# Moving two layer norms between engines in the first stage of a fused two-layer MetaFormer kernel

## The diff under test

The first norm's root and shift are written as two rows of 512 to DRAM and read back spread over the partitions; VectorE then multiplies x by the one and adds the other, channel-major, and ScalarE applies tanh in one operation of 512 columns. The turn back is gone. The second norm's mean and variance go from VectorE's statistics to ScalarE: four passes that sum, four that square, over pieces of 128. VectorE's product with the rows now writes a plain tile `scaled`; ScalarE copies it transposed into `wx`, and VectorE takes the statistics from `scaled` one step later. x is loaded eight tiles ahead rather than five; the turns of x read it with a stride. Two chunks of stage B are loaded before the last steps rather than four, and five rather than three after them. Elsewhere semaphores are reused with an offset.

Cut to the core:

```diff
 # tensor_a, step c
-                if has(1):
-                    wait(pe, z_ready, r, c + 1)
-                    wait(pe, basis_ready, r, c - 1, per=DEG, sub=1)
-                    wait(pe, z2_ready, r, c - 1)
-                    turn(p_z[(c + 1) % 2], z_tm[:, (c + 1) % 2, :], z_turned)
...
 # scalar_a, step c
                 if has(1):
                     k = (c + 1) % 2
-                    wait(act, z_turned, r, c + 1)
+                    wait(act, z_ready, r, c + 1)
                     wait(act, conv_done, r, c - 1)
-                    act.activation(z2[:, k, :], p_z[k], ACT.Square).then_inc(z2_ready, 1)
+                    act.activation(z2[:, k, :], z[:, k, :], ACT.Square).then_inc(z2_ready, 1)
                     wait(act, z2_ready, r, c + 1)
                     act.activation(basis[:, k, 0, :], z2[:, k, :], ACT.Exp, scale=-0.5 * Z_SCALE ** 2)\
                        .then_inc(gauss_ready, 1)
                 if has(2):
                     k = c % 2
-                    wait(act, shift_ready, r, c + 2)
-                    wait(act, z_turned, r, c)
-                    normalise(z_tm[:, k, :], ACT.Tanh, p_x[k], rstd[:, k, :], shift[:, k, :], z_ready)
+                    wait(act, z_in_ready, r, c + 2)
+                    wait(act, basis_ready, r, c, per=DEG, sub=1)
+                    act.activation(z[:, k, :], z_in[:, k, :], ACT.Tanh).then_inc(z_ready, 1)
+                if has(-1):
+                    n = c - 1
+                    wait(act, x1_turned, r, n)
...
+                    for j in range(SUB):
...
+                        act.activation(squares[:, j % 2, :], p_x1[:, j * P:(j + 1) * P], ACT.Copy, scale=-float(P) ** -1.5,
+                                       accum_out=minus2[:, n % 2, j:j + 1]).then_inc(square_done, 1)
+                    for j in range(SUB):
...
+                        act.activation(squares[:, j % 2, :], p_x1[:, j * P:(j + 1) * P], ACT.Square, scale=float(P) ** -0.5,
+                                       bias=minus2[:, n % 2, j:j + 1], accum_out=var2[:, n % 2, j:j + 1]).then_inc(square_done, 1)
...
+                if has(-3):
+                    n = c - 3
...
+                    wait(act, scaled_ready, r, n)
+                    rows = slice(part * TILE_ROWS, (part + 1) * TILE_ROWS)
+                    act.activation(wx[:, b % 2, :].rearrange("p (s r) -> p s r", r=IMG_H)[:, :, rows],
+                                   scaled[:, n % 2, :].rearrange("p (r s) -> p s r", s=IMG_W), ACT.Copy).then_inc(wx_ready, 1)
...
 # vector_a, step c
-                if has(2):
-                    shifts(r, c + 2, rstd_ready, moments, rstd, shift, z_ready, shift_ready)
+                if has(4):
+                    n = c + 4
+                    wait(dve, rstd_ready, r, n)
+                    dve.scalar_tensor_tensor(lines[:, n % ROWS_RING, 1, :], moments[:, n % 2, :, 0], -1.0,
+                                             lines[:, n % ROWS_RING, 0, :], ALU.mult, ALU.mult).then_inc(shift_ready, 1)
                 if has(-1):
 ...                                            # x1 = p_conv + x_in
                 if has(1):
                     basis_functions(r, c + 1, 1, 3)
-                if has(-1):
-                    token_moments(r, c - 1, x1_turned, p_x1, sub_stats2, sub2_done, moments2, moments2_ready, eps2_added)
+                if has(3):
+                    n = c + 3
+                    k = n % 2
+                    alone(dve, lines_loaded[k], 128 * r + 16 * (n // 2 + 1))
+                    wait(dve, z_ready, r, n - 2)
+                    dve.tensor_tensor(z_in[:, k, :], x_in[:, n % X_RING, :], line_rows[:, n % ROWS_RING, 0, :], ALU.mult)\
+                       .then_inc(z_scaled, 1)
                 if has(1):
                     basis_functions(r, c + 1, 3, 6)
+                if has(5):
+                    token_moments(r, c + 5, x_turned, p_x[(c + 5) % 2], sub_stats, sub_done, moments, moments_ready, shift_ready)
+                if has(1):
+                    basis_functions(r, c + 1, 6, 8)
                 if has(3):
-                    token_moments(r, c + 3, x_turned, p_x[(c + 3) % 2], sub_stats, sub_done, moments, moments_ready)
+                    n = c + 3
+                    wait(dve, z_scaled, r, n)
+                    dve.tensor_tensor(z_in[:, n % 2, :], z_in[:, n % 2, :], line_rows[:, n % ROWS_RING, 1, :], ALU.add)\
+                       .then_inc(z_in_ready, 1)
                 if has(1):
-                    basis_functions(r, c + 1, 6, DEG + 1)
+                    basis_functions(r, c + 1, 8, DEG + 1)
+                if has(-4):
+                    n = c - 4
+                    wait(dve, scaled_ready, r, n)
...
+                    dve.bn_stats(dst, scaled[:, n % 2, :]).then_inc(stats_ready, 1)
                 if has(-3):
...
                     alone(dve, rows_loaded[n % 2], 128 * r + 16 * (n // 2 + 1))
                     wait(dve, wx_done, r, n)
-                    dve.tensor_tensor(wx[:, b % 2, :].rearrange("p (s r) -> p s r", r=IMG_H)[:, :, rows],
-                                      p_wx.rearrange("p (r s) -> p s r", s=IMG_W),
-                                      rstd_rows[:, n % ROWS_RING, :].rearrange("p (r s) -> p s r", s=IMG_W), ALU.mult)\
-                       .then_inc(wx_ready, 1)
-                if has(-11):
...
-                    dve.bn_stats(dst, wx[:, b % 2, part * TOK:(part + 1) * TOK]).then_inc(stats_ready, 1)
+                    wait(dve, wx_ready, r, n - 2)
+                    dve.tensor_tensor(scaled[:, n % 2, :], p_wx[:], rstd_rows[:, n % ROWS_RING, :], ALU.mult).then_inc(scaled_ready, 1)
...
 # gpsimd_a, step c: as before the second norm's root of tile c-1, then the first norm's
-                if has(3):
-                    n = c + 3
+                if has(5):
+                    n = c + 5
...
 # start of stage B
-        PRELOADED = ((0, 0), (1, 0), (2, 0), (0, 1))
-        LOADED_LAST = ((1, 1), (2, 1), (0, 2))
+        PRELOADED = ((0, 0), (1, 0))
+        LOADED_LAST = ((2, 0), (0, 1), (1, 1), (2, 1), (0, 2))
```

More of the change, by code:

```diff
@@ L68, in metaformer @@
     out_img = out.rearrange("b c h w -> b c (h w)")
-    x1_dram, wx_dram, y_dram, x3_dram, prob_dram, expert_dram, *token_dram, rstd_dram, root_dram = scratch
+    x1_dram, wx_dram, y_dram, x3_dram, prob_dram, expert_dram, *token_dram, rstd_dram, root_dram, line_dram = scratch
     ctx = ExitStack()
@@ L77, in sem, with wait @@
             return ctx.enter_context(nc.semaphore(name))
-        def wait(eng, s, r, c, per=1, sub=None, unroll=16):
+        def wait(eng, s, r, c, per=1, sub=None, unroll=16, base=0):
             sub = per if sub is None else sub
             if not isinstance(r, int) or c >= 0:
-                eng.wait_ge(s, per * unroll * r + per * c + sub)
+                eng.wait_ge(s, per * unroll * r + per * c + sub + base)
         def wait_slot(eng, slots, r, c, unroll=16):
@@ L125, in metaformer @@
         bet = sb("bet", [P, 1], scope=scope_a)
-        X_RING = 8
+        X_RING = 16
         ROWS_RING = 4
@@ L131, in metaformer @@
         var_eps = sb("var_eps", [P, 2, SUB], scope=scope_a)
-        rstd = sb("rstd", [P, 2, SUB], scope=scope_a)
-        shift = sb("shift", [P, 2, SUB], scope=scope_a)
-        z_tm = sb("z_tm", [P, 2, TOK], scope=scope_a)
+        lines = sb("lines", [P, ROWS_RING, 2, SUB], scope=scope_a)
+        line_rows = sb("line_rows", [P, ROWS_RING, 2, TOK], scope=scope_a)
+        z_in = sb("z_in", [P, 2, TOK], scope=scope_a)
+        z = sb("z", [P, 2, TOK], scope=scope_a)
         z2 = sb("z2", [P, 2, TOK], scope=scope_a)
@@ L137, in metaformer @@
         x1 = sb("x1", [P, 4, TOK], scope=scope_a)
-        sub_stats2 = sb("sub_stats2", [P, 2, SUB, 6], scope=scope_a)
-        moments2 = sb("moments2", [P, 2, SUB, 2], scope=scope_a)
+        squares = sb("squares", [P, 2, P], scope=scope_a)
+        var2 = sb("var2", [P, 2, SUB], scope=scope_a)
+        minus2 = sb("minus2", [P, 2, SUB], scope=scope_a)
+        scaled = sb("scaled", [P, 2, TOK], scope=scope_a)
         var2_eps = sb("var2_eps", [P, 2, SUB], scope=scope_a)
@@ L147, in metaformer @@
         scope_a.close()
-        p_x, p_z, p_conv, p_x1, p_wx = (banks[0], banks[7]), (banks[1], banks[5]), banks[2:4], banks[4], banks[6]
+        p_x, p_conv, p_x1, p_wx = (banks[0], banks[7]), banks[2:4], banks[4], banks[6]
         weights_loaded = sem("weights_loaded")
@@ L163, in metaformer @@
         z_ready = sem("z_ready")
-        z_turned = sem("z_turned")
+        z_scaled = sem("z_scaled")
+        z_in_ready = sem("z_in_ready")
+        lines_stored = sem("lines_stored")
+        lines_loaded = [sem(f"lines_loaded{i}") for i in range(2)]
         z2_ready = sem("z2_ready")
@@ L171, in metaformer @@
         x1_turned = sem("x1_turned")
-        sub2_done = sem("sub2_done")
+        scaled_ready = sem("scaled_ready")
+        square_done = sem("square_done")
         moments2_ready = sem("moments2_ready")
@@ L237, in metaformer @@
```

(164 more changed lines are left out.)

12 lines of the change are left out of this document (3 added, 9 removed).

## The computation

```python
# x: (32, 128, 64, 64) float32; tokens = 32 * 64 * 64, channels = 128
x = x + conv(_ln_c(x), weights)     # norm over the 128 channels (eps 1e-6), tanh, scale,
                                    # 9 Hermite functions of it, each through a 128x128 matrix, summed
t = _to_tokens(x)
t = t + ffn(_ln_t(t), W, V, gamma, beta)
#   second norm over the 128 channels (eps 1e-5), then Wx = t @ W.T,
#   batch norm of Wx over all tokens, then a recurrence y = sigmoid(wx_t + y @ V.T) along the rows
```

## The kernel as it stood

| what | before |
|---|---|
| time, median of 3 | 5092.59 us |
| profiled execution: its time / its span | 5097.26 us / 5095.6 us |
| whole span: busy PE / VectorE / ScalarE / GpSimd | 4345.3 / 4018.8 / 1722.8 / 2082.0 us |
| 1000 to 2000 us (inside stage A): busy PE / VectorE / ScalarE / GpSimd | 974.68 / 913.23 / 254.78 / 363.99 us |
| same stretch: granted clock, share of DMA engines, GB/s | 1.00, 0.35, 102 |
| 2680 to 2720 us (start of stage B): share of DMA engines, GB/s | 0.97, 360 |

### One profiled run, no edit

One profiled execution on the slowest core, in us unless ns is written; L12 is line 12 of the kernel. 1 busy time (PEld: TensorE's weight loads), 2 busy tenths in 40 slices (PEclk: granted clock), 3 DMA queues, 4 the chain that ended last, 5 costly groups with the idle time before them and its releaser, 6 DMA issues. The chain is left out here.

```text
span 5095.6 us, 77188 instructions
## 1 busy us (share of the span) xinstructions
PE 4345.3 (85%) x15937; PEld 2401.9 (47%) x15937; DVE 4018.8 (79%) x12720; ACT 1722.8 (34%) x3867; POOL 2082.0 (41%) x2516
## 2 busy tenths in 40 slices
PE   8999999999999999999997847777777777754777
PEld 4444444444444444444443315565565655622333
DVE  8998999999999999999987746778877787841444
ACT  2222222222222222222226735555555555620000
POOL 3333333333333333333320007777777777720000
PEclk9999999999999999999998978899998898967666
DMA  2333333333333333333349997777777786758999
GB/s 76 111 99 103 107 94 111 92 109 94 110 92 110 93 110 101 102 108 93 111 132 354 398 368 242 236 239 251 227 253 231 238 257 222 241 196 327 374 413 382
DMA packets 497497, 969.21 MB, mean 190 GB/s; under 512 B 111216, under 2 KB 117808, under 8 KB 484848
## 3 DMA queue, kind: packets, MB, share of 16 engines
q1 hardware_dynamic: 492528, 956.38, 56.3%
q0 software_dynamic: 4608, 9.58, 0.7%
HBM read 526.43 MB, written 439.35 MB: 190 GB/s over the span
## 5 line engine op out<-in xcount | busy, mean ns | idle before, releaser
L578 PE MATMUL psum<-basis,herm 128*128 128x512 f32 x4608 | 2148.2, 593 | 0.0
L578 PEld LDWEIGHTS psum<-basis,herm 128*128 128x128 f32 x4608 | 820.1, 191 | 738.4 <-issue 672.9
L734 DVE SCALAR_TENSOR_TENSOR basis<-z,basis 128x512 f32<-128x512 f32 x1792 | 1127.2, 675 | 0.0
L629 ACT ACTIVATE z<-psum 128x512 f32<-128x512 f32 x256 | 152.8, 597 | 1939.5 <-PE psum L564 1939.5
L657 POOL TENSOR_TENSOR rstd<-var_eps,minus_half 128x4 f32<-128x4 f32 x512 | 680.3, 1329 | 40.3
L655 POOL TENSOR_TENSOR var_eps<-moments,eps_t 128x4 f32<-128x4 f32 x256 | 140.9, 550 | 1340.9 <-DVE moments L712 952.0
L1082 PE MATMUL psum<-band,blur_in 128*128 128x320 f32 (+4 forms) x2944 | 655.5, 376 | 0.0
L1082 PEld LDWEIGHTS psum<-band,blur_in 128*128 128x128 f32 x2944 | 534.8, 206 | 111.1 <-issue 20.4
L1125 ACT ACTIVATE blur_in<-blur_in,shift_c,root 128x128 f32<-128x128 f32 x1024 | 421.3, 482 | 385.0 <-POOL shift_c L1194 384.8
L707 DVE BATCH_NORM_STATS2 sub_stats<-psum 128x6 f32<-128x128 f32 x2048 | 451.1, 281 | 3.3 <-PE psum L595 1.7
L1190 POOL TENSOR_TENSOR root<-var_sum,half 128x8 f32<-128x8 f32 (+1 forms) x263 | 424.4, 1614 | 1.7 <-POOL minus_c L1184 0.5
(11 more groups left out here) (140 smaller groups left out, 5281.5 us busy)
## 6 DMA issues: line engine op xcount, KB each, us to landing
chunk<-wx_dram SPq DMA_DIRECT2D x36, 2048.0 KB, 19.1
token_dram<-tokens SPq DMA_DIRECT2D x256, 260.0 KB, 5.0
x_in<-in_x_dram SPq DMA_DIRECT2D x256, 256.0 KB, 3.0
x_dram<-x SPq DMA_DIRECT2D x256, 256.0 KB, 2.0
rstd_rows<-rstd_dram SPq DMA_DIRECT2D x256, 256.0 KB, 3.4
wx_dram<-wx SPq DMA_DIRECT2D x32, 2048.0 KB, 6.6
y_dram<-chunk SPq DMA_DIRECT2D x32, 2048.0 KB, 18.6
x_ring<-x_dram SPq DMA_DIRECT2D x256, 256.0 KB, 4.2
```

Source lines behind the costliest of these rows:

```text
L578: mm = pe.matmul(p_conv[c % 2][:], herm[:, k, :], basis[:, c % 2, k, :], start=(k == 0), stop=(k == DEG))
L734: dve.scalar_tensor_tensor(basis[:, k, d, :], z2[:, k, :], float(CENTRE[d]), basis[:, k, d - 2, :], ALU.subtract, ALU.mult).then_inc(basis ...
```

## On the chip

Run time went up by 4.8%.

The kernel after takes 5340.85 us (median of four runs, 5335.62 to 5345.41) against 5093.14 us before in the same comparison: a ratio of 1.0485, 95% interval 1.0472 to 1.0499. It is 248 us slower. The profiled execution has a span of 5343.0 us, against 5095.6 us.

A forecast was written before the change was run, and what follows sets the result against it. The prediction took the loop through ScalarE's copy to bound stage A: a step of 10.65 us, +0.34 us, over 256 tiles +87 us, plus 15 us for start and chunks, makes 5195 us, 8 times in 10 between 5110 and 5290.

The forecast's parts named there:

- a loop that the change closes: Stage A: `scaled`, ScalarE's copy, square and exponential, then VectorE's first basis function; VectorE idles about 1.15 us, step 10.53 us before stride.
- VectorE's own work falls from 9.82 to 9.38 us a step: Stage A, VectorE: minus 1.33 us statistics, minus 0.35 us transposed writing, plus 1.24 us for a product and a sum.
- The copy costs 0.60 us: Stage A, ScalarE: copy into `wx` priced as the square, 0.60 us; its strided read raised the step from 10.53 to 10.65 us.
- The addition of x and the shift fill 0.75 us of the wait: Stage A, VectorE: these two operations fill 0.75 us of the 1.89 us before the first basis function.
- 87 us were forecast: Stage A: a step of 10.65 us instead of 10.31 us, +0.34 us, over 256 tiles adds 87 us.
- 15 us for the longer start and the chunks of stage B: Longer start through DRAM and two more chunks to load before stage B add 15 us, by estimate.
- The strongest way to the other side: Stage A: copy hides, TensorE's shed turn saves 0.60 us a step, about 4955 us; chance 0.18 for faster by over 0.2%.
- The rival cause: Stage A, from the experiments: ScalarE's eight passes, then GpSimd's two roots, hold VectorE at its step's opening shift; no chance given.

## Looking back

### Why the prediction was right in its direction and mechanism, and wrong in its size

The forecast was 5195 us with a range of 5110 to 5290; the kernel takes 5340.85 us. The main cause of the slowdown is a loop that the change closes: VectorE's last operation of a step makes `scaled`, ScalarE must copy it transposed into `wx` before it may square and exponentiate the next tile, and VectorE's first basis function waits for that exponential. With the copy alone moved to the tile of the step before, so that it waits for nothing, the kernel took 5060.73 us, 280 us less and 0.6% faster than before the change; VectorE's wait fell from 1.71 to 0.48 us a step and TensorE became the bound (978.72 of 1000 us busy). The forecast had this loop. What failed is its sum, above all the price of the copy: 0.72 us was forecast from its start to Square, and 1.01 us was measured.

- *VectorE's own work falls from 9.82 to 9.38 us a step, and the loop makes it idle: right.* In a step of 11.09 us it idles 1.67 us before the first basis function, which leaves 9.42 us. Square to first basis function was forecast at 1.29 us and took 1.30 us.
- *The copy costs 0.60 us, priced as a plain square of 512 columns, and 0.12 us more for its strided access, 0.72 us in all: this is the term of the sum that was mis-sized most.* It takes 1.10 us, and Square starts 1.01 us after its start. Written in the order in which it is read, so that `wx` is not transposed, the copy took 0.63 us and the kernel 5252.57 us, 88 us less and inside the forecast's range; the forecast had allowed the stride 0.12 us over 256 tiles, 31 us. The forecast had even read that transposing cost VectorE 0.35 us, and then allowed a third of that. On ScalarE it costs 0.47 us, more than on VectorE. The Trainium skill, on the page "ScalarE: Activation LUTs" (section "What ACT_TABLE_LOAD costs"), gives an ACTIVATE with immediate scale and bias 186 + 0.833 N ns, by estimate 612 ns for 512 columns: the trace agrees for the plain operations (617 ns for Square) and not for this copy (1097 ns). The Trainium skill, on the page "SBUF — State Buffer" (section "Door 1: The DMA port swizzle"), says that each access that crosses to a new 16-byte line pays a penalty: the trace fits that for steps of 256 bytes (1.10 us against 0.63 us), and no run here tests the 16 bytes. With the copy's loops swapped the strided write took the same 1.10 us as the strided read.
- *The addition of x and the shift fill 0.75 us of the wait: nearly.* They took 0.75 us again, but the shift starts 0.08 us before `scaled` ends, so 0.67 us of it lies behind that end; and the copy starts 0.03 us after it. So the wait is 0.03 + 1.01 + 1.30 - 0.67 = 1.67 us where 1.27 us were forecast, stride included: 0.29 us of the difference is the copy's, 0.11 us that of these two. The step is 11.1 us rather than 10.65 us. From the first basis function to VectorE's last product of stage A the 256 steps take 207 us more than before where 87 us were forecast, and the missing 120 us are the main part of the 146 us by which the forecast fell short.
- *15 us for the longer start and the chunks of stage B: too little.* The first basis function comes 12.0 us later, and from VectorE's last product of stage A to stage B it is 8.8 us longer, because the last store of `wx` is issued behind five chunk loads (15.33 us) rather than three (6.11 us). Stages C and D take another 19.9 us, which the forecast did not have at all: 1643.04 us before, 1662.94 us after, and 1661 to 1667 us in the four altered kernels. Their arithmetic is the same. The time is lost at six places of stage C, one in 32 tiles, where TensorE now stands idle for 8.7 to 9.3 us with no wait that the profile shows; the change touches the stage's semaphores and the placing of its code, and which of these does it stays open.
- *The strongest way to the other side, ScalarE ahead of VectorE so that the copy hides and each step is 0.60 us shorter than before the change: not what happened, but half of it is what one step of delay makes.* With the copy one step late the step is 10.0 us, limited by TensorE and 0.3 us shorter than before the change. By the traces that wins 77 us in stage A, of which the longer start, the wait before stage B and stage C take back 45 us.
- *The rival cause, ScalarE's eight passes and GpSimd's roots: not it.* With the four squaring passes made twice, the kernel took 5348.88 us, 8 us more where 1.36 us in each of 256 steps would have been some 350 us. ScalarE waits 5.7 us a step for `scaled`, and the passes lie in that time.

### What to carry to other kernels

An operation moved to an idle engine still stands in that engine's order: look at what follows it there and who waits for that, not at the engine's busy share (ScalarE was 47% busy when its copy set the step). If the moved operation consumes the last result of a step and precedes what the next step needs first, let it work one step late. Price an access from a row with the same access pattern: the transposing row of the old engine showed the penalty, and the plain row of the new engine did not.

### What was unexpected of the hardware

A ScalarE copy of 128 by 512 float32 with a step of 256 bytes on one side takes 1.10 us whether the step is in the read or in the write, and 0.63 us plain. VectorE's product, with the same step in both of its inputs (one of them in PSUM), took 1.03 us against 0.67 us plain. A pass over 128 columns that also sums shows as two instructions, here for the squares of the kernel after, 392 ns and 233 ns that overlap:

```profile
L666 ACT ACTIVATE squares<-psum,minus 128x128 f32<-128x128 f32 x360 | 128.4, 392 | 0.0
...
L666 ACT ACTIVATION_READ_ACCUMULATOR squares<-psum,minus 128x1 f32 x359 | 83.7, 233 | 0.0
```

Eight such passes still take only 2.5 us of a step (1506.59 to 1509.10 us).
